# Attention on eight cores: probabilities turned as nine blocks a head instead of twelve, their products with the tokens taken over four heads instead of two, and another order of steps

## What was changed

For each head the early rows are now laid out with their four blocks of 32 rows in reverse order (blocks 3, 2, 1, 0), and the first four blocks of tokens are placed as 0, 3, 2, 1. In the transposed view of the last three token blocks, the late rows leave 32, 64 and 96 columns unused by causality; the early rows' probabilities of three token blocks fall into just those columns, and GpSimd adds them onto the late ones (`merged`, one addition of 128x384 a head). So a head has eight turned blocks plus one of the early rows, and a pair has five turns T (four of four blocks, one of two blocks) instead of six of four. U is taken every second pair, over four heads at once: two steps for the late rows (eight token blocks each) and two for the early rows (four each). `probs` is one set of buffers for four heads, not two sets for two. V reads the mixed tokens of its pair from a buffer for four heads. The table of times is replaced as a whole, with a row for each of the eight pairs, and with it the order of the convolution layer's steps. The experts' second bias loads at the end of the scores instead of at the start. The mask has a separate table for the early rows.

```diff
-PAIR_START = 959.21
-PAIR_PERIOD = 26.98
+PAIR_START = 85.0
+PAIR_PERIOD = 25.0
 PAIR_AT = {
...
-    "T": [[-3.24, -3.16, 17.32, 17.4, 20.92, 22.07], [4.04, 6.34, 11.89, 12.94, 17.6, 17.76], [3.22, 9.04, 12.21, 20.33, 21.69, 27.03], [3.14, 7.69, 12.44, 20.4, 21.61, 25.94], [2.58, 2.7, 12.15, 22.31, 22.35, 22.47]],
-    "U": [[28.63, 38.75], [28.05, 37.15], [28.51, 36.79], [28.51, 36.78], [37.95, 37.99]],
+    "T": [[14.19, 14.26, 17.79, 24.16, 24.53], [6.24, 9.06, 9.36, 27.68, 32.3], [13.14, 17.63, 18.69, 22.83, 34.18], [13.42, 13.98, 17.82, 19.03, 19.87], [19.83, 20.16, 20.34, 20.84, 36.04], [11.5, 12.45, 21.39, 21.61, 22.64], [20.27, 22.22, 24.66, 30.91, 33.3], [9.6, 19.9, 22, 22.26, 24.03]],
+    "U": [[], [33.68, 33.69, 40.32, 41.06], [], [19.88, 44.82, 44.84, 45.06], [], [23.39, 45.18, 45.2, 46.08], [], [29.4, 33.38, 33.39, 33.4]],
...
-                       for u in range(count) for k, at in enumerate(pairs[u if u < 3 else 3 if u < 7 else u - 3])]
+                       for u in range(count) for k, at in enumerate(pairs[row(u)])]
...
 CONV_TURNS = [step for step in ORDER if step[0] in ("turn", "z_turn", "own_rows", "own_turn")]
 RING = 3
 RING_OPS = [step for step in ORDER if step[0] in ("proj", "U") or step[:2] == ("V", 0)]
+QUAD = 4
+PLACE = (0, 3, 2, 1, 4, 5, 6, 7)
+OWN_BLOCKS = (3, 2, 1, 0, 4, 5, 6, 7)
+MERGED = 3
...
-        self.mask = sb("mask", [P, SEQ])
+        self.mask = [sb(f"mask_{n}", [P, w]) for n, w in (("late", SEQ), ("early", HALF))]
...
 
-    both = [[sb(f"both_{part}{i}", [P, KB // 2, 2, ROWS], F32R) for part in "hl"] for i in range(2)]
-    late = [[sb(f"late_{part}{i}", [P, KB // 2, 2, P], F32R) for part in "hl"] for i in range(2)]
-    mixed = [sb(f"mixed_{part}", [P, DC, 2 * ROWS], F32R) for part in "hl"]
+    probs = [sb(f"probs_{part}", [P, 2 + TG + MERGED, QUAD, P], F32R) for part in "hl"]
+    mixed = [sb(f"mixed_{part}", [P, DC, 2, QUAD, P], F32R) for part in "hl"]
     value = [sb(f"value_{part}", [P, 2, ROWS], F32R) for part in "hl"]
...
 
 
 
-    seen = 2 * OWN
-
-    def turned_probs(part, p, j, c):
-        if c == 0:
-            return late[p % 2][part][:, :, j, :]
-        if c == 1:
-            return both[p % 2][part][:, 0:2, j, :]
-        return both[p % 2][part][:, 2:4, j, seen:ROWS]
-
-    def turned_psum(c):
-        if c == 0:
-            return ps_t[:].rearrange("p (b q) -> p b q", q=P)
-        blocks = ps_t[:].rearrange("p (b q) -> p b q", q=ROWS)
-        return blocks if c == 1 else blocks[:, :, seen:ROWS]
+    def turned_probs(part, p, k):
+        heads = 2 * (p % 2)
+        if k == 4:
+            return probs[part][:, 0, heads:heads + 2, :]
+        return probs[part][:, 1 + TG * (k % 2):1 + TG + TG * (k % 2), heads + k // 2, :]
+
+    def turned_psum(k):
+        blocks = ps_t[:].rearrange("p (b q) -> p b q", q=P)
+        return blocks[:, 0:2, :] if k == 4 else blocks
 
     def sync(sp):
 
...
             elif op in ("norm_long", "norm_short"):
-                short, done = ((0, long_normed), (1, short_normed))[op == "norm_short"]
                 pool.wait_ge(recip_done, 2 * p + k + 1)
-                nc.gpsimd.tensor_scalar(prob[k][short][:], prob[k][short][:], rinv[:, 2 * k + short:2 * k + short + 1], 1.0,
-                                        ALU.mult, ALU.mult).then_inc(done, 1)
+                long, short = prob[k]
+                if op == "norm_long":
+                    nc.gpsimd.tensor_scalar(long[:], long[:], rinv[:, 2 * k:2 * k + 1], 1.0,
+                                            ALU.mult, ALU.mult).then_inc(long_normed, 1)
+                else:
+
+                    nc.gpsimd.tensor_scalar(short[:], short[:], rinv[:, 2 * k + 1:2 * k + 2], 1.0,
+                                            ALU.mult, ALU.mult).then_inc(short_normed, 1)
+                    pool.wait_ge(long_normed, 2 * p + k + 1)
+                    pool.wait_ge(short_normed, 2 * p + k + 1)
+                    both = long[:, SEQ - MERGED * P:SEQ]
+                    nc.gpsimd.tensor_tensor(both, both, short[:, P:HALF], ALU.add).then_inc(merged, 1)
             elif op == "qk_hi":
 
                 wait(pool, proj_done, 6 * (p - 1))
...
-                wait(act, t_done, 6 * (p - 1) + 3 * j + 3)
+                wait(act, t_done, 5 * (p - 1) + (5 if short else 2 * j + 2))
                 nc.scalar.activation(prob[j][short][:], (ps_long, ps_short)[short][:], ACT.Exp, scale=-1.0,
                                      bias=nmax[:, k:k + 1], accum_out=rsum[:, k:k + 1]).then_inc(exp_done, 1)
             elif op == "p_hi":
 
-                j, c = k // 3, k % 3
-                act.wait_ge(t_done, 6 * p + k + 1)
-                wait(act, u_done, 2 * (p - 1))
-                nc.scalar.activation(turned_probs(0, p, j, c), turned_psum(c), ACT.Copy).then_inc(p_hi, 1)
+                act.wait_ge(t_done, 5 * p + k + 1)
+                wait(act, u_done, QUAD * (p // 2) - (2 if k in (0, 2) else 0))
+                nc.scalar.activation(turned_probs(0, p, k), turned_psum(k), ACT.Copy).then_inc(p_hi, 1)
             elif op == "u_hi":
-                act.wait_ge(u_done, 2 * p + k + 1)
-                wait(act, v_done, 2 * p)
-                nc.scalar.activation(mixed[0][:, k, :], ring("U", k, p), ACT.Copy).then_inc(u_hi, 1)
+                act.wait_ge(u_done, 2 * (p - 1) + k + 1)
+                wait(act, v_done, 2 * (p - 1))
+                nc.scalar.activation(mixed[0][:, k % 2, 1 - k // 2].rearrange("p h q -> p (h q)"), ring("U", k, p),
+                                     ACT.Copy).then_inc(u_hi, 1)
             elif op == "o_hi":
 
                 act.wait_ge(v_done, 2 * p + 2)
...
             elif op == "T":
-                j, c = k // 3, k % 3
                 if p + k == 0:
                     pe.wait_ge(sh.gate_out, 2 * IB)
-                wait(pe, p_lo, 6 * p + k)
+                wait(pe, p_lo, 5 * p + k)
                 heat(nc, sh, (op, k, p), ps_t[:, 0:P])
-                pe.wait_ge(long_normed, 2 * p + j + 1)
-                if c:
-                    pe.wait_ge(short_normed, 2 * p + j + 1)
-                blocks = range(KB // 2, KB) if c == 0 else range(2 * c - 2, 2 * c)
-                parts = [(0, b) for b in blocks] if c == 0 else [(short, b) for b in blocks for short in (1, 0)]
-                for at, (short, b) in enumerate(parts):
-                    ins = nc.tensor.transpose(ps_t[:, at * P:(at + 1) * P], prob[j][short][:, b * P:(b + 1) * P],
-                                              sh.ident[:])
+                j = k // 2
+                if k == 4:
+                    pe.wait_ge(short_normed, 2 * p + 2)
+                    parts = [prob[head][1][:, 0:P] for head in range(2)]
+                elif k % 2:
+                    pe.wait_ge(merged, 2 * p + j + 1)
+                    parts = [prob[j][0][:, b * P:(b + 1) * P] for b in range(TG, KB)]
+                else:
+                    pe.wait_ge(long_normed, 2 * p + j + 1)
+                    parts = [prob[j][0][:, b * P:(b + 1) * P] for b in range(TG)]
+                for at, part in enumerate(parts):
+                    ins = nc.tensor.transpose(ps_t[:, at * P:(at + 1) * P], part, sh.ident[:])
                 ins.then_inc(t_done, 1)
             elif op == "U":
 
 
                 ring_free(pe, op, k, p)
                 heat(nc, sh, (op, k, p), ring(op, k, p)[:, 0:P])
-                if p == 0:
+                if p == 1:
                     pe.wait_ge(sh.tok_lo, 2 * HALVES)
-                pe.wait_ge(p_lo, 6 * p + 6)
-                out = ring(op, k, p).rearrange("p (j q) -> p j q", j=2)
-                for b in range(KB):
-                    first = b * OWN
+                pe.wait_ge(p_lo, 5 * p + (4 if k < 2 else 5))
+                out = ring(op, k, p).rearrange("p (h q) -> p h q", h=QUAD)
+                late, c = k < 2, k % 2
+                last = (KB if late else TG) - 1
+                for b in range(last + 1):
+
+                    if late:
+                        cols, slot = slice(OWN * max(0, b - TG), P), 1 + PLACE[b]
+                    else:
+                        cols, slot = slice(0, P - OWN * b), 2 + KB - 1 - b if b else 0
                     for n, (x, y) in enumerate(WHOLE):
-                        probs = both[p % 2][y][:, b, :, first:ROWS] if b < KB // 2 else late[p % 2][y][:, b - KB // 2, :, first - P:P]
-                        ins = nc.tensor.matmul(out[:, :, first:ROWS], sh.tok[x][:, b, k * P:(k + 1) * P], probs,
-                                               start=(b + n == 0), stop=(b == KB - 1 and n == 2))
+                        ins = nc.tensor.matmul(out[:, :, cols], sh.tok[x][:, b, c * P:(c + 1) * P], probs[y][:, slot, :, cols],
+                                               start=(b + n == 0), stop=(b == last and n == 2))
                 ins.then_inc(u_done, 1)
             elif op == "V":
-                pe.wait_ge(u_lo, 2 * p + 2)
+                pe.wait_ge(u_lo, QUAD * (p // 2 + 1))
```

(85 more changed lines are left out.)

119 lines of the change are left out of this document (45 added, 74 removed), and 8 rows, old and new, of the table CONV_AT.

## What the kernel has to compute

```python
x = x + conv_layer(layernorm(x))
h1 = layernorm(layernorm(x)) * ln1_w + ln1_b      # [B, 1024, 256]
q, k, v = (h1 @ w + b for w, b in ...)            # 16 heads of 128
q, k = rotary(q), rotary(k)
scores = einsum('bhqd,bhkd->bhqk', q, k) / sqrt(128)
probs = softmax(where(causal, scores, -inf))
a = einsum('bhqk,bhkd->bhqd', probs, v) @ wo + bo
h = x + a
x = h + moe(layernorm(h))
```

## The kernel as it stood

| what | value |
|---|---|
| time, median of 3 runs | 308.79 us (308.74 to 309.01) |
| the profiled execution's own time | 308.79 us |
| its span, slowest core (core 3) | 307.0 us |
| spans of the 8 cores | 303.8 to 307.0 us |
| TensorE (PE) busy | 280.7 us, 91% |
| VectorE (DVE) busy | 227.2 us, 74% |
| ScalarE (ACT) busy | 197.3 us, 64% |
| GpSimd (POOL) busy | 193.7 us, 63% |
| chain that ended last | PE 66%, DVE 15%, ACT 11%, POOL 3%, issue 3% |

### Its profile

The page is one execution under the profiler, slowest core; times in us unless marked ns, Lnnn a source line. Parts: engine busy times, 40 slices in busy tenths (PEclk is TensorE's granted clock), DMA queues, the critical chain, the costliest instruction groups (busy, mean ns, idle before and its releaser), DMA issues.

```text
span 307.0 us, 4710 instructions; the slowest of 8 cores (303.8 to 307.0 us)
## 1 busy us (share of the span) xinstructions
PE 280.7 (91%) x1688; PEld 242.5 (79%) x1688; DVE 227.2 (74%) x481; ACT 197.3 (64%) x374; POOL 193.7 (63%) x204
## 2 busy tenths in 40 slices
PE   8997898877786999999999999999999989888996
PEld 7865697865564788889898888888988979777995
DVE  2796497586899889777978887887888885422685
ACT  1466738527788779668777787787878774421160
POOL 1055978723787768568649748939746786875321
PEclk9997999789799999999999999999999999999999
DMA  6980000010040102001200400300020204012001
GB/s 152 308 286 10 0 2 1 0 68 3 0 137 1 61 9 68 2 0 67 73 0 1 139 0 2 137 0 3 26 114 0 69 0 138 1 70 68 2 0 34
DMA packets 7390, 15.77 MB, mean 51 GB/s; under 512 B 1860, under 2 KB 3912, under 8 KB 7240
## 3 DMA queue, kind: packets, MB, share of 16 engines
q1 hardware_dynamic: 7368, 15.48, 15.6%
HBM read 15.22 MB, written 0.26 MB: 50 GB/s over the span
## 4 chain that ended last, share of the span: by engine, by line
PE 66%; DVE 15%; ACT 11%; issue 3%; POOL 3%; DVEq 0%; ACTq 0%; POOLq 0%
PE b_ps_ring L987 18%; PE b_ps_ring L936 15%; PE b_ps_t L971 6%; PE b_ps_long L957 5%; ACT b_swp L837 5%; DVE a_ps_in L540 4%; PE a_ps_out L596 3%; PE b_ps_ring L998 3%; PE b_ps_w L1006 3%; PE b_ps_short L957 3%; PE a_ps_in L661 3%; PE a_ps_out L675 2%; POOL b_swp L803 2%; DVE b_ps_ring L889 2%; DVE b_ps_ring L882 1%
## 5 line engine op out<-in xcount | busy, mean ns | idle before, releaser
L837 ACT ACTIVATE b_swp<-b_ps_ring,bias 64x512 f32<-64x512 f32 (+1 forms) x96 | 58.8, 612 | 12.4 <-PE b_ps_ring L936 10.5
L803 POOL TENSOR_TENSOR b_swp<-b_swp,rope 128x512 f32<-128x512 f32 x32 | 41.3, 1291 | 35.0 <-ACT b_swp L837 34.3
L882 DVE SCALAR_TENSOR_TENSOR b_ps_ring<-b_ps_ring,bias,rope 128x512 f32<-128x512 f32 x32 | 24.1, 754 | 10.6 <-ACT b_swp L837 10.4
L889 DVE TENSOR_TENSOR b_ps_ring<-b_ps_ring,b_swp 128x512 f32<-128x512 f32 (+1 forms) x48 | 29.2, 608 | 2.4 <-POOL b_swp L803 1.3
L971 PE MATMUL b_ps_t<-ident,b_prob_long 128*128 128x128 f32 x128 | 25.8, 276 | 1.9 <-DVE b_both_l L907 1.3
L224 POOL TENSOR_TENSOR qk_l<-raw_qk,qk_h 128x512 fp32r<-128x512 f32 x20 | 26.3, 1314 | 0.5
L233 POOL TENSOR_TENSOR vo_l<-raw_vo,vo_h 128x512 fp32r<-128x512 f32 x20 | 25.6, 1286 | 0.4
L936 PE MATMUL b_ps_ring<-h_h,qk_h 128*128 128x512 f32 x64 | 22.9, 439 | 3.2 <-DVE b_k_l L893 2.1
L858 ACT ACTIVATE b_both_h<-b_ps_t 128x512 fp32r<-128x512 f32 (+1 forms) x32 | 17.4, 544 | 12.6 <-PE b_ps_t L971 12.4
L845 ACT ACTIVATE b_k_h<-b_ps_ring 128x512 fp32r<-128x512 f32 x32 | 19.1, 599 | 9.4 <-DVE b_ps_ring L889 9.3
L987 PE MATMUL b_ps_ring<-b_both_h,tok_h 128*128 128x512 f32 (+1 forms) x64 | 23.5, 367 | 1.7 <-DVE b_both_l L907 1.7
(11 more groups left out here) (238 smaller groups left out, 867.2 us busy)
## 6 DMA issues: line engine op xcount, KB each, us to landing
raw_qk<-w_qk_dram SPq DMA_DIRECT2D x10, 512.0 KB, 3.3
raw_vo<-w_vo_dram SPq DMA_DIRECT2D x10, 512.0 KB, 3.3
a_x<-x_dram SPq DMA_DIRECT2D x4, 256.0 KB, 6.3
a_wi<-w_in_t_dram SPq DMA_DIRECT2D x4, 256.0 KB, 6.3
rope<-rope_dram SPq DMA_DIRECT2D x1, 1024.0 KB, 10.6
a_wo<-w_out_t_dram SPq DMA_DIRECT2D x1, 512.0 KB, 8.2
mask<-mask_dram SPq DMA_DIRECT2D x1, 512.0 KB, 10.3
rope_own<-rope_own_dram SPq DMA_DIRECT2D x1, 256.0 KB, 10.9
```

Of the source, the lines that this page charges most:

```text
L803: nc.gpsimd.tensor_tensor(swp[:, k % 2, 0:n], swp[:, k % 2, 0:n], table(1, r), ALU.mult).then_inc(sin_done, 1)
L837: ins = nc.scalar.activation(swp[to, k % 2, 0:n], ring("proj", k, p)[of, 0:n], ACT.Identity, bias=sh.bias[of, int(r < 2), head:head + 1])
L882: nc.vector.scalar_tensor_tensor(out=ps, in0=ps, scalar=sh.bias[:, int(r < 2), head:head + 1], in1=table(0, r), op0=ALU.add, op1=ALU.mult) ...
L889: nc.vector.tensor_tensor(ps, ps, swp[:, k % 2, 0:n], ALU.add).then_inc(added, 1)
```

## Expected

TensorE was taken to set the pace through the middle of attention; about 10.5 us less work and 5 us given back, rounded to -6.5 us, gave 302.3 us, with a range from 296.0 to 309.5 us.

## Timing with the edit

Run time went up by 1.3%.

| what | before | after |
|---|---|---|
| time, median of 3 runs | 308.79 us (308.74 to 309.01) | 312.56 us (312.13 to 313.74) |
| ratio after/before | | 1.0128 (95% interval 1.0084 to 1.0172) |
| the profiled execution's own time | 308.79 us | 312.56 us |
| its span, slowest core | 307.0 us | 310.8 us |
| spans of the 8 cores | 303.8 to 307.0 us | 306.3 to 310.8 us |

All times in this text are of executions in which no die had fallen back to a clearly lower clock; slower ones (one of 334.9 us, for example) are left out.

What follows compares the result with a forecast made beforehand.

Steps and rivals of the forecast that it cites:

- The work taken away: TensorE, whole attention: 48 turns fewer, 5.9 us, and token products in 288 matmuls instead of 384, 4 to 5 us; about 10.5 us.
- So TensorE work taken away there should come off the end nearly in full: Middle of attention: TensorE, busy 24.89 of 25 us, sets the pace, until another engine's order stands in the way.
- 5 us given back: Estimated losses against the TensorE saving: 2.5 us in the ramp and 2.5 us at the end.
- The product over four heads: Token products of four heads on TensorE: 13.3 us where 14.3 us were needed, 1.0 us saved for four heads.
- The way to the first token product: Ramp, 75 to 100 us: the first pair's token products cannot fill gaps until the second pair is turned; 2.5 us lost.
- the rounding from -5.5 to -6.5 us: Whole sum: rounded to -6.5 us for some idle time that the new order wins back in the ramp.
- The middle: Middle of attention: TensorE sets the pace, GpSimd's sixteen additions are off the path; no loss given.
- The end: Last turns: no token products of the last four heads can run between them; 2.5 us lost.
- The way to the other side that was named: Each pair: TensorE waits about 1.7 us on GpSimd and copies; with ramp and end 311.5 us; slower at 0.14.

## Looking back

### Why the prediction was wrong

The forecast was 302.3 us; 312.6 us was measured, outside the range and on the other side.

**The work taken away: right, a little high.** The prediction took 5.9 us of turns and 4 to 5 us of token products off TensorE, 10.5 us together. By the matmuls of the traces, each at its measured price, TensorE's work up to the last output product fell from 243.5 to 233.7 us, 9.7 us. The product over four heads was put at 13.3 us and takes 13.28 us.

**"So TensorE work taken away there should come off the end nearly in full", with 5 us given back: this is the step that failed.** The median core lost 15.4 us more (time beyond that work: idle, at the lower clock, or restarting behind a gap) and ended 5.7 us later. Of the sum's terms:

- The way to the first token product was given 2.5 us, and the rounding from -5.5 to -6.5 us took 1.0 us of it back for idle time won by the new order, with no row for it. The lost time grew by 2.5 us ahead of the first score product and by 6.5 us (5.8 to 12.3) from there to the first token product, which now starts at 126 instead of 104 us.
- The middle, from the first token product to the last turn, was given nothing. It lost 5.8 us more (5.8 to 11.6).
- The end was given 2.5 us. From the last turn to the last output product TensorE loses 3.3 us before and 3.2 us after, so this term was not needed.

The prediction read the full TensorE of the kernel before (24.89 of 25 us) as a property of the stage. The rows say that it was one of the mix: a pair's token products (7.1 us) stood as filler between the turns of another pair. The change takes them every second pair only, so they are missing where the other engines are loaded.

**The main cause.** TensorE's lost time grew by 15.4 us, more than its work fell. 12.3 us of the growth lie between the first score product and the last turn (11.6 to 23.9 us), where TensorE now waits for the other engines ahead of its turns. Its idle time there doubled, from 7.8 to 15.5 us, and most of the growth is in the waits ahead of turns, which went from 5.1 to 11.7 us (core 2 of each kernel); the rest of the 12.3 us is time at the lower clock and restarts. First the kernel before, then the changed one (who waited, for what: us in total, times, longest us):

```profile
PE b_ps_t L971 <- DVE b_both_l L907: 2.5, 4, 0.9
PE b_ps_t L971 <- DVE b_late_l L907: 2.1, 2, 1.4
PE b_ps_t L971 <- POOL b_prob_long L807: 0.5, 1, 0.5
```

```profile
PE b_ps_t L987 <- DVE b_probs_l L918: 5.3, 9, 1.4
PE b_ps_t L987 <- POOL b_prob_long L811: 3.5, 5, 1.9
PE b_ps_t L987 <- POOL b_prob_long L820: 2.9, 3, 2.3
```

The token products are now taken in four lumps (from 150 to 175 us not one of their matmuls runs, from 175 to 200 us all 72 of one lump), and the program alternates between stretches in which TensorE is full and the others have room, and stretches of projections, scores and turns, in which TensorE waits. Three stretches of the changed kernel's slowest core, and two of the kernel before:

```profile
core 3: us, PE busy (x) PEld busy (x) DVE busy (x) ACT busy (x) POOL busy (x), PEclk, DMA share, GB/s
...
150.00:175.00 25.00, 23.36 (x141) 19.71 (x140) 22.32 (x44) 21.03 (x41) 21.95 (x23) 1.00 0.07 22
175.00:200.00 25.00, 24.79 (x131) 20.68 (x129) 17.20 (x33) 16.89 (x32) 19.99 (x21) 1.00 0.18 64
...
246.00:265.00 19.00, 15.31 (x98) 12.62 (x98) 14.29 (x29) 12.79 (x26) 15.32 (x18) 1.00 0.16 56
```

```profile
core 3: us, PE busy (x) PEld busy (x) DVE busy (x) ACT busy (x) POOL busy (x), PEclk, DMA share, GB/s
...
150.00:175.00 25.00, 24.88 (x155) 22.23 (x154) 20.27 (x40) 18.88 (x37) 17.96 (x19) 1.00 0.13 43
...
250.00:269.00 19.00, 16.74 (x112) 14.91 (x112) 10.65 (x23) 9.79 (x22) 14.88 (x17) 1.00 0.17 56
```

In the 19 us ahead of its last turn the changed kernel has 3.69 us of idle TensorE, the kernel before 2.26 us.

How far the other engines are the cause was tested by making the rotary step short on ScalarE, GpSimd and VectorE in both kernels, TensorE's matmuls unchanged. The changed kernel fell by 11.7 us to 300.8 us, the kernel before by 8.4 us to 300.4 us, and the gap from 3.8 to 0.4 us. Waits ahead of turns fell from 11.7 to 6.3 us in the one and from 5.1 to 4.5 us in the other. Lost time between the first score product and the last turn fell by 11.3 us and by 5.4 us. So 5.9 us of the 12.3 us lost there in excess is shown to hang on those steps, which is nearly the whole gap between the median cores (5.7 us, 0.3 us with the edit); the other 6.4 us is not. It is no single engine: with most of VectorE's subtractions behind the turns left out the changed kernel gained only 1.3 us, no more than the kernel before did with the same edit, and without GpSimd's additions it took 313.8 us, nothing less.

The Trainium skill, Perfetto Trace Analysis, section Optimization Strategy, says that where a kernel has regimes with different busiest engines, interleaving them may make it faster. The traces agree, from the other side: VectorE's load, 20.1 to 21.3 of 25 us in every stretch from 100 to 250 us before, swings between 17.13 and 22.32 of 25 us from 125 to 250 us in the changed kernel, which is the slower one.

**The way to the other side that was named: its size was right, its mechanism only in part.** It gave 311.5 us for waits on GpSimd and on copies, from one set of turned probabilities and from the additions ahead of the turns. Waits of that kind are there, but they are not those of the additions: without them nothing came back. So the size was luck in part. A second set of buffers for four heads was not tried, so its part is open.

**What stays open.** Whether the four heads or the new order costs the time. With U for each pair and nine turned blocks, in the order of the kernel before, the kernel took 318.7 us: 2.0 us more work and 7.9 us more lost time than before. Half of the 15.4 us is thus of the size that nine turns in an order made for twelve blocks lose without any U over four heads; there 4.6 us were waits of projections for a bank, against 1.4 us before, and leaving out the subtractions did not bring the loss back (8.8 us above its counterpart still). From that kernel to the changed one the work falls by 11.7 us and 7.5 us more are lost, so beside that kernel U over four heads and its order are a gain; whether another order would lose less was not tried. With the rotary step, the subtractions and the additions all cut down, the changed kernel still lost 10.6 us between the first score product and the last turn, and why is open. A core's lower clock has its part too: cores at the same granted clock of 0.989 end at 304.4 to 305.5 us before and at 306.3 to 308.1 us after, so 1 to 4 us of the difference are there at an equal clock. Between the first score product and the last turn the clock fell on two of eight cores before and on five after, and with the short rotary step on none in either kernel.

### What to carry to other kernels

An engine that is full in every stretch may be full because its work is spread evenly as filler; before work is batched to make it cheaper, ask what it filled, and load each stretch anew without it. A saving on the fullest engine is worth its size only if the others have room for the shorter period in every stretch: here VectorE, ScalarE and GpSimd had 18 to 21 of 25 us already. An earlier start ahead of a stretch with another limit can be worth nothing: with the old order of steps ahead of the first turn, 3.6 us gained ahead of the first scores were gone by the first token product. And price a merged step by a measured run of its own: 36 matmuls of up to 256 columns were put at 4.28 us and took 4.05 us, which over sixteen of them is 3.7 us.

### What the runs showed of the hardware

In the changed kernel TensorE's clock fell behind gaps of idle time ahead of the first U, on five of the eight cores. In the slowest core's timeline a turn that waited 2.25 us for GpSimd is followed by matmuls at about half speed; the same turn and the same projection 14 us later, at the full clock, are the last two lines (start, length of the group, in brackets the idle time before it):

```profile
96.83 1.08 PE L987 MATMUL b_ps_t<-ident,b_prob_long 128*128 128x128 f32 x4 [2.25 <-POOL b_prob_long L820]
97.57 1.20 PE L948 MATMUL b_ps_ring<-h_h,qk_h 128*128 128x512 f32 x2
98.57 1.05 PE L948 MATMUL b_ps_ring<-h_l,qk_h 128*128 128x512 f32 x2
...
111.24 0.63 PE L987 MATMUL b_ps_t<-ident,b_prob_long 128*128 128x128 f32 x4
111.62 0.71 PE L948 MATMUL b_ps_ring<-h_h,qk_h 128*128 128x512 f32 x2
```

The granted clock was 0.66 from 95 to 100 us, so part of the stretch ran at the level of 1.2 GHz and the rest at 2.4 GHz. By the Trainium skill, TensorE: Matmul & The Clock Gate, Part 1, the array's clock is gated down when the engine has little to do; the trace agrees, with the drop behind 2.25 us of idle time. It does not follow every such gap: three cores of the same execution had the same wait (2.23 to 2.26 us) and kept a clock of 1.00.

A group of 512-column matmuls of this 32-bit format ran at 0.232 us each (six in 1.39 us). Below 256 columns the price hardly falls: 12 of 256 columns took 1.43 us, 0.119 us each, and 36 of 64 to 256 columns 4.05 us, 0.113 us each. That is why 72 matmuls on four heads (13.28 us) beat 96 on two heads (4 x 3.57 = 14.3 us), and why the same split on two heads costs 4 x 4.05 = 16.2 us.

With the rotary step, the subtractions and the additions all cut down in the changed kernel, the cores of one run ended between 292.1 us at a granted clock of 1.000 and 297.4 us at 0.977. The slowest core, at the lower clock, hides what the others gain.
